# The attention of a four-layer kernel: a product cut in half around turns of probabilities, and the weighing put last in the step

## The chip, the cores and the metric

The kernel runs on one core of one Trainium2 chip. The metric is the device time of one execution in microseconds (us); less is better. All data are float32.

## The reference, cut to what matters

Input `x` has the shape (8, 512, 512): 8 sequences (called batches here) of 512 positions and 512 features. Three recurrent layers are added to it one after the other, then a causal attention with 16 heads of 32 features:

```
x = x + gated_recurrence(x, cond, ...)      # 512 steps in time
x = x + tanh_recurrence(x, cond, Wx1, Wh1, b1)
x = x + tanh_recurrence(x, cond, Wx2, Wh2, b2)
qkv = x @ c_attn_w + c_attn_b               # q, k, v: 512 features each
k, v = [k_image; k], [v_image; v]           # one further key and value, from cond
scores = q @ k.T / sqrt(32); causal: MASK_OUT = -10000 above the diagonal; + mask
out = softmax(scores) @ v                   # per head
x = x + out @ c_proj_w + c_proj_b
```

The change touches the attention alone.

## The kernel before, in words

The program has a setup, a scan that runs the three recurrences together in 548 steps (up to about 2820 us of the span), a short attention setup, and the attention, from about 2924 us to the end. Each engine has its own queue of instructions and runs it strictly in the order written; engines wait for one another by counting semaphores. That order is written out by hand in `attention`.

The attention's work is cut into 128 units, `UNITS`: batch `u` (8), group of four heads `hg` (4), block of 128 queries `qc` (4). Unit `i` has `qc = i % 4`; `l = i % 16` is its place in its batch. A unit with `qc` sees `qc + 1` blocks of keys. In step `i`, TensorE's queue holds, in this order:

1. `scores(i)` (L753): scores of unit `i`, four heads in four 32-row strips of the array, into banks 0 to 3. VectorE (`scores_of`) adds the mask and takes minima; ScalarE takes exponentials in step `i + 1` (`exps`, L847).
2. `turn(i - 2, 0, 2)`: the probabilities of unit `i - 2` are transposed, 128 x 128 at a time. One turn has `qc + 2` parts, which go to banks 4 and 5 in alternation. Part r up to `qc` is four transposes (L774). The last part transposes `shares` (the reciprocals of the sums, L779) and `extras` (L780), and for `qc` = 0 it also has a small product with the image's key (L759). ScalarE copies each part out (`keep_turn`, L860, and L866 and L870 for the last part) and counts `turn_kept`; a part waits until the one two before it is copied. The last part also waits for `sums_ready`, which VectorE gives in `sums_of` (L965, L969).
3. the first job of the step, `product(*jobs[0])`, if there is one: four matmuls (eight records of 512 columns) into bank 6, or for `rows` four transposes (L726). VectorE copies the result out in `keep` and counts `product_kept`. Every product waits until the one before it is kept, since all of them use bank 6.
4. `weigh(i - 3)` (L796, L802): values weighted by the transposed probabilities of unit `i - 3`, four heads in four 32-column strips, into bank 7. After `qc` = 3 VectorE multiplies bank 7 by the shares (L1035), which counts `weighed_kept`; products `proj` wait for that.
5. `turn(i - 2, 2, None)`: the remaining parts of the turn (none for `qc` = 0).
6. further jobs of the step.

ScalarE's order in a step is: copies of parts 0 and 1, exponentials of unit `i - 1`, copies of the remaining parts. At `l` = 9 it then makes weights of hidden keys for the next batch (`hidden_exps`, L878). VectorE's order is: scores of unit `i`, `keep` of each job, `sums_of(i - 1)`, and in steps with `i % 4 == 2` the multiplication L1035.

Which jobs a step has is a table by `l`:

```
OWN = {0: [("k", 1), ("v", 3)], 1: [("q", 1)], 2: [("hidden", 0)], 4: [("k", 2)], 5: [("q", 2)],
       8: [("k", 3)], 9: [("q", 3)]}
OF_LAST = {3: [("proj", 0)], 6: [("proj", 1)], 7: [("proj", 2)], 10: [("proj", 3)]}
ROWS_OF_LAST = {2: [("rows", 0)], 5: [("rows", 1)], 6: [("rows", 2)], 9: [("rows", 3)]}
OF_NEXT = {11: [("v", 0)], 12: [("k", 0)], 13: [("q", 0)], 14: [("v", 1)], 15: [("v", 2)]}
```

In batches 1 to 7, steps `l` = 0, 2, 5, 6 and 9 have two jobs. Batch 0 has no `proj` and no `rows`, the last batch has no jobs from `l` = 11 on. Product lines by kind: `k` and `q` L730, `v` L719, `hidden` L713 and L715, `proj` L736, `rows` L726. After unit 127, three more steps finish the turns and weighings; two of them also project the last batch (`project`, L736 and L740).

Of the kernel before, what the change touches and what calls it, by code (L numbers as in the profile page):

```python
# [25 lines left out]
P = 128  # L26
B, T, D = 8, 512, 512
KC = D // P
# [471 lines left out]
HG = 4  # L500
HPG = 4
HD = P // HPG
QC = T // P
PER = HG * QC
UNITS = B * PER
# [32 lines left out]
def unit(i):  # L538
    return i // PER, i % PER // QC, i % QC
# [111 lines left out]
def attention(nc, mem, sems, a, out):  # L651


    s = sems
# [8 lines left out]
    def image_of(i):  # L663

        return i // QC + 1 if i % QC == 0 and i // QC + 1 < B * HG else None

    def probs_blocks(i):
        u, hg, qc = unit(i)
        return [(g, k) for g in range(HPG) for k in range(qc + 1)]
# [8 lines left out]
    with nc.Block(no_gpsimd_drain=True) as block:  # L678

        @block.sync  # L680
        def _(sp):
            def load_mask(u):
                if u:
                    sp.wait_ge(s.mask_used, u)
                sp.dma_start(mem.mask_all[:, :], a["mask"][u, :].partition_broadcast(P)).then_inc(s.mask_in, 16)
                sp.dma_start(mem.mask_col[:, :], a["mask"][u, :].rearrange("(k p) -> p k", p=P),
                             allow_slow_non_contiguous=True).then_inc(s.mask_in, 16)

            load_mask(0)
            load_mask(1)  # L690
            for u in range(B):
                if u + 2 < B:
                    load_mask(u + 2)
                for tc in range(QC):
                    if u + 1 < B:
                        sp.wait_ge(s.product_kept, place[u, "proj", tc] + 1)
                    else:
                        sp.wait_ge(s.out_rows, tc + 1)
                    sp.dma_start(out[u, tc * P:(tc + 1) * P, :].rearrange("t (k c) -> t k c", k=KC),
                                 mem.X[:, :, u, tc * P:(tc + 1) * P]).then_inc(s.out_sent, 16)  # L700
            sp.wait_ge(s.out_sent, 16 * QC * B)

        @block.tensor
        def _(pe):
            def product(u, kind, c):
                n = place[u, kind, c]
                if n:
                    pe.wait_ge(s.product_kept, n)
                bank = mem.banks[6]
                if kind == "hidden":  # L710

                    pe.wait_ge(s.hidden_ready, u + 1)
                    pe.matmul(bank[:, :], mem.pick[:, u, :], mem.v_rows[:, :], start=True, stop=False)  # L713
                    for kc in range(1, QC):
                        mm = pe.matmul(bank[:, :], mem.hidden_w[:, kc - 1, :], mem.v[:, u % 2, kc, :],  # L715
                                       start=False, stop=(kc == QC - 1))
                elif kind == "v":
                    for k in range(KC):
                        mm = pe.matmul(bank[:, :], mem.X[:, k, u, c * P:(c + 1) * P],  # L719
                                       mem.w_qkv[:, k, 2 * D:3 * D], start=(k == 0), stop=(k == KC - 1))  # L720
                elif kind == "proj":
                    pe.wait_ge(s.weighed_kept, HG * (u + 1))
                    mm = project(bank, u, c, range(HG), False)
                elif kind == "rows":
                    for k in range(KC):
                        mm = pe.transpose(bank[:, k * P:(k + 1) * P], mem.X[:, k, u, c * P:(c + 1) * P], mem.ident[:, :])  # L726
                else:
                    at = (0 if kind == "q" else D) + c * P
                    for k in range(KC):
                        mm = pe.matmul(bank[:, :], mem.w_qkv[:, k, at:at + P], mem.X[:, k, u, :],  # L730
                                       start=(k == 0), stop=(k == KC - 1))
                mm.then_inc(s.product_done, 1)

            def project(bank, u, tc, groups, residual):
                for k in groups:
                    mm = pe.matmul(bank[:, :], mem.attnT[u % 2][:, k, tc * P:(tc + 1) * P],  # L736
                                   mem.w_proj[:, k, :], start=(k == 0), stop=(k == HG - 1), skip_group_check=True)
                if residual:
                    for k in range(KC):
                        mm = pe.matmul(bank[:, k * P:(k + 1) * P], mem.X[:, k, u, tc * P:(tc + 1) * P],  # L740
                                       mem.ident[:, :], start=False, stop=False, skip_group_check=True)
                return mm

            def scores(i):
                u, hg, qc = unit(i)
                keys = keys_of(qc)
                if qc == 0:
                    pe.wait_ge(s.product_kept, place[u, "q", hg] + 1)
                for g in range(HPG):
                    if i:  # L750
                        pe.wait_ge(s.scores_read, HPG * (i - 1) + g + 1)
                    rows = slice(HD * g, HD * (g + 1))
                    pe.matmul(mem.banks[g][:, 0:keys.stop - keys.start], mem.qT[rows, hg % 2, qc * P:(qc + 1) * P],  # L753
                              mem.kT[rows, hg % 2, keys], start=True, stop=True).then_inc(s.scores_done, 1)

            def image_products(bank, at, group):
                u, hg = group // HG, group % HG
                pe.wait_ge(s.product_kept, place[u, "q", hg] + 1)
                return pe.matmul(bank[:, at:at + HPG], mem.qT[:, hg % 2, T - P:T], mem.k_image[:, u, hg, :],  # L759
                                 start=True, stop=True, skip_group_check=True)  # L760

            def turn(v, first, last):
                u, hg, qc = unit(v)
                blocks = probs_blocks(v)
                for r in range(qc + 2)[first:last]:
                    q = ended[v] + r
                    if q >= 2:
                        pe.wait_ge(s.turn_kept, q - 1)
                    bank = mem.banks[4 + q % 2]
                    if r <= qc:  # L770
                        if r == 0:
                            pe.wait_ge(s.exps_done, HPG * (v + 1))
                        for x, (g, k) in enumerate(blocks[HPG * r:HPG * (r + 1)]):
                            mm = pe.transpose(bank[:, x * P:(x + 1) * P],  # L774
                                              mem.probs[qc][:, g, 1 + k * P:1 + (k + 1) * P], mem.ident[:, :])
                    else:
                        pe.wait_ge(s.sums_ready, v + 1)
                        pe.wait_ge(s.extras_in, v + 1)
                        pe.transpose(bank[:, P:2 * P], mem.shares[:, v % RING, :], mem.ident[:, :])  # L779
                        mm = pe.transpose(bank[0:EXTRAS * HPG, 0:P], mem.extras[:, v % RING, :], mem.ident[:, :])  # L780
                        if image_of(v) is not None:
                            mm = image_products(bank, 2 * P, image_of(v))
                    mm.then_inc(s.turned, 1)

            def weigh(v):
# [19 lines left out]
                mm.then_inc(s.weighed, 1)  # L805

            product(0, "k", 0)
            product(0, "q", 0)
            image_products(mem.banks[4], 0, 0).then_inc(s.image_made, 1)
            for job in HEAD_START[2:]:  # L810
                product(0, *job)
            pe.wait_ge(s.image_kept, 1)
            for i in range(UNITS + 3):
                if i < UNITS:
                    scores(i)
                if 2 <= i < UNITS + 2:
                    turn(i - 2, 0, 2)
                jobs = jobs_of(i) if i < UNITS else []
                if jobs:
                    product(*jobs[0])  # L820
                if i >= UNITS and i < UNITS + 2:
                    pe.wait_ge(s.scores_read, HPG * UNITS)
                    for tc in (0, 1) if i == UNITS else (2, 3):
                        project(mem.banks[tc], B - 1, tc, range(HG - 1), True)
                if i >= 3:
                    weigh(i - 3)
                if 2 <= i < UNITS + 2:
                    turn(i - 2, 2, None)
                for job in jobs[1:]:
                    product(*job)  # L830
            pe.wait_ge(s.weighed_kept, HG * B)
            for tc in range(QC):
                project(mem.banks[tc], B - 1, tc, [HG - 1], False).then_inc(s.projected, 1)
# [450 lines left out]
```

## Time and profile before

| | |
|---|---|
| Median of 3 runs | 3901.76 us (3895.54 to 3902.09) |
| Profiled execution, its own time | 3889.26 us |
| Its span, first to last instruction | 3887.5 us |
| Mean granted TensorE clock over the span | 0.993 |
| Busy share of the span: TensorE, VectorE, ScalarE | 97%, 61%, 28% |

The rows used further on are from this one execution. Times of rows count from the start of its span. TensorE's records come in two kinds: PE (matmuls and transposes) and PEld (loads of weights, which overlap). Durations of single matmul records contain the time in which results drain; successive records overlap, so what a run of records costs is the time from its start to the start of the next run.

### The profile page before, as it was taken

To read this page: it belongs to the slowest core of one execution; us is meant where nothing else is said; L and a number is where in the kernel's file an instruction comes from. 1 tells how busy PE (TensorE), PEld (TensorE's weight loads), DVE (VectorE), ACT (ScalarE), POOL (GpSimd) and SP (SyncE) were. 2 spreads that over 40 slices of the span, in tenths; PEclk is the share of its full clock that TensorE was granted. 3 is DMA by queue.
4 is the path that set the end of the run, shared out by engine and by line. 5 is a ranking of instruction groups with operands and counts; after the bars stand their busy time and mean duration, and the time that the engine had idled before them with its cause. 6 is when DMAs were issued, how large, how long until landed. Compare 5 with 4: busy or idle time off the path is not lost. (4 is left out here: it accounts for less than half of the span.)

```text
span 3887.5 us, 170553 instructions
## 1 busy us (share of the span) xinstructions
PE 3772.9 (97%) x77572; PEld 2491.0 (64%) x77572; DVE 2362.2 (61%) x8931; ACT 1101.2 (28%) x3961; POOL 36.8 (1%) x181
## 2 busy tenths in 40 slices
PE   7999999999999999999999999999868999999998
PEld 5777666667776666677766666677534555555555
DVE  4566666666666666666666666666535666766665
ACT  2221111111111111111111111111104555655565
POOL 0000000000000000000000000000000000000000
PEclk9999999999999999999999999999979999999999
DMA  4100000000000000000000000000100000000000
GB/s 170 31 4 3 3 3 3 3 4 3 3 3 3 3 3 4 3 3 3 3 3 4 3 3 3 3 3 3 68 1 7 12 9 12 15 12 12 13 9 20
DMA packets 34249, 46.64 MB, mean 12 GB/s; under 512 B 5819, under 2 KB 22251, under 8 KB 33526
## 3 DMA queue, kind: packets, MB, share of 16 engines
q1 hardware_dynamic: 31222, 29.43, 2.4%
q8 instruction: 610, 9.99, 1.1%
q10 hardware_dynamic: 2304, 6.29, 0.4%
q14 instruction: 113, 0.93, 0.1%
HBM read 27.33 MB, written 8.39 MB: 9 GB/s over the span
## 5 line engine op out<-in xcount | busy, mean ns | idle before, releaser
L189 PE MATMUL bank<-wh,h 128*16 128x256 f32 (+1 forms) x16960 | 987.7, 374 | 32.3 <-ACT h L238 32.3
L167 PE MATMUL bank<-wh,h 128*8 128x256 f32 x16352 | 976.1, 379 | 9.0 <-DVE h L361 9.0
L189 PEld LDWEIGHTS bank<-wh,h 128*16 128x16 f32 (+1 forms) x16960 | 490.2, 97 | 339.6 <-ACT h L238 45.3
L167 PEld LDWEIGHTS bank<-wh,h 128*8 128x8 f32 x16352 | 444.8, 90 | 345.8 <-DVE h L361 20.0
L333 DVE STREAM_TRANSPOSE tp<-bank 128x256 f32<-128x256 f32 x512 | 230.2, 450 | 607.0 <-PE bank L167 605.3
L173 PE MATMUL bank<-wh,h 128*8 128x128 f32 x16352 | 540.0, 273 | 0.0
L173 PEld LDWEIGHTS bank<-wh,h 128*8 128x8 f32 x16352 | 447.1, 90 | 108.2
L243 ACT ACTIVATE gates_sb<-pre_sb 128x32 f32<-128x32 f32 x512 | 117.3, 229 | 1207.7 <-DVE pre_sb L335 1207.7
L208 PE MATMUL bank<-first,w_qkv 128*32 128x128 f32 x11904 | 393.1, 273 | 0.0
L208 PEld LDWEIGHTS bank<-first,w_qkv 128*32 128x32 f32 x11904 | 339.9, 110 | 64.3
L238 ACT ACTIVATE h<-sum 128x64 f32<-128x64 f32 (+1 forms) x530 | 135.0, 255 | 779.5 <-DVE sum L285 779.5
L275 DVE STREAM_TRANSPOSE tp<-bank 128x256 f32<-128x256 f32 (+1 forms) x530 | 233.4, 440 | 129.7 <-PE bank L189 62.5
L299 DVE TENSOR_SCALAR xw<-bank,biasT 128x128 f32<-128x128 f32 x628 | 208.1, 348 | 158.3 <-PE bank L208 124.3
L847 ACT ACTIVATE probs<-probs,neg_max 128x385 f32<-128x385 f32 (+3 forms) x512 | 280.1, 553 | 0.0
L860 ACT COPY probsT<-bank 128x512 f32<-128x512 f32 x320 | 175.0, 588 | 333.7 <-PE bank L774 333.7
L208 PE MATMUL bank<-stage,wx 128*32 128x128 f32 x8192 | 247.9, 273 | 2.2 <-issue 2.2
L208 PEld LDWEIGHTS bank<-stage,wx 128*32 128x32 f32 x8192 | 229.1, 110 | 24.8 <-issue 2.9
L730 PE MATMUL bank<-X,w_qkv 128*128 128x512 f32 x512 | 233.0, 598 | 10.0 <-PEq L100 6.5
L943 DVE CUSTOM_DVE_ANT_0 probs<-bank,addends 128x385 f32<-128x385 f32 (+3 forms) x512 | 217.8, 482 | 31.6 <-PE bank L753 30.4
L340 DVE STREAM_TRANSPOSE tp<-bank 128x128 f32<-128x128 f32 x512 | 162.3, 317 | 79.8 <-PE bank L173 74.2
L774 PE MATMUL bank<-ident,probs 128*128 128x128 f32 x1280 | 184.0, 283 | 8.0 <-ACT probs L847 6.7
L774 PEld LDWEIGHTS bank<-ident,probs 128*128 128x128 f32 x1280 | 137.4, 142 | 78.4 <-issue 55.1
(146 smaller groups left out, 3148.6 us busy)
## 6 DMA issues: line engine op xcount, KB each, us to landing
xrows<-in_x_dram SPq DMA_DIRECT2D x32, 256.0 KB, 2.9
out_dram<-X SPq DMA_DIRECT2D x32, 256.0 KB, 2.6
w_qkv<-in_L_cond_c_attn_w_dram SPq DMA_DIRECT2D x1, 3072.0 KB, 17.7
w_qkv<-in_L_cond_w_W_dram ACTq DMA_DIRECT2D x4, 512.0 KB, 7.6
wh<-in_L_cond_w_W_dram ACTq DMA_DIRECT2D x4, 512.0 KB, 13.4
wx<-in_L_cond_Wx_dram SPq DMA_DIRECT2D x2, 1024.0 KB, 7.2
wh<-in_L_cond_Wh_dram SPq DMA_DIRECT2D x2, 1024.0 KB, 10.0
mask_all<-in_mask_Bx1x1xS_ff_dram SPq DMA_DIRECT2D x8, 256.0 KB, 3.2
```

What stands on the lines that cost most here:

```text
L167: mm = pe.matmul(mem.ps0[32 * j:32 * j + B, 0:2 * P], state[:, k, :], columns_of(mem.wh0[:, k, 0:3:2, :], j), start=(k == 0), stop=(k == K ...
L173: mm = pe.matmul(mem.ps0o[32 * j:32 * j + B, 0:P], state[:, k, :], columns_of(mem.wh0[:, k, 1:2, :], j), start=(k == 0), stop=(k == KC - 1))
L189: mm = pe.matmul(mem.ps12[32 * j:32 * j + B * len(ls), P * l0:P * l1], h12[:, k, (n - 1) % HR, l0:l1, :].rearrange("p l b -> p (l b)"), co ...
L208: mm = pe.matmul(mem.fillps[n % 2][32 * j:32 * (j + 1), f * N:(f + 1) * N], mem.wx[layer][:, k, at:at + 32], rows, start=(k == 0), stop=(k ...
L275: nc.vector.transpose(mem.tp12[:, P * l0:P * l1], mem.ps12[:, P * l0:P * l1]).then_inc(s.turned12, 1)
L299: ins = nc.vector.tensor_scalar(dst, mem.fillps[n % 2][:, f * N:(f + 1) * N].rearrange("p (t b) -> p t b", b=B), mem.biasT[:, bias:bias + ...
L333: nc.vector.transpose(mem.tp0[:, 0:2 * P], mem.ps0[:, 0:2 * P]).then_inc(s.turned0, 1)
L730: mm = pe.matmul(bank[:, :], mem.w_qkv[:, k, at:at + P], mem.X[:, k, u, :], start=(k == 0), stop=(k == KC - 1))
L774: mm = pe.transpose(bank[:, x * P:(x + 1) * P], mem.probs[qc][:, g, 1 + k * P:1 + (k + 1) * P], mem.ident[:, :])
L847: nc.scalar.activation(row, row, ACT.Exp, bias=mem.neg_max[:, slot, g:g + 1], scale=-1.0, accum_out=mem.sums[:, slot, g:g + 1]).then_inc(s ...
L860: nc.scalar.copy(mem.probsT[v % 2][:, HPG * r * P:HPG * (r + 1) * P], bank[:, :]).then_inc(s.turn_kept, 1)
L943: nc.vector.tensor_tensor_reduce(out=mem.probs[qc][:, g, keys], in0=mem.banks[g][:, 0:m], in1=mem.addends[:, TRI[qc]:TRI[qc] + m], scale=1 ...
```

## The change: what it does

The order of TensorE's queue within a step is changed; no other engine's code is. `product` gets a parameter `part`, a slice of its four matmuls: its waits stand ahead of the first matmul, its count behind the last. The matmuls themselves are the same as before (`proj` is written out in `product` instead of calling `project`). The step then has this order: `scores(i)`, parts 0 and 1 of the turn, the first half of the first job (two of its four matmuls), parts 2 and 3 of the turn, the second half of the first job, the projection of the last batch (in the two steps that have it), part 4 of the turn, the further jobs, and last `weigh(i - 3)`.

```
             def product(u, kind, c, part=slice(0, KC)):
                 n = place[u, kind, c]
-                if n:
+                if n and part.start == 0:
                     pe.wait_ge(s.product_kept, n)
...
+                if kind == "proj" and part.start == 0:
+                    pe.wait_ge(s.weighed_kept, HG * (u + 1))
+                at = (0 if kind == "q" else D) + c * P
+                for k in range(KC)[part]:
+                    first, last = k == 0, k == KC - 1
...
+                    else:
+                        mm = pe.matmul(bank[:, :], mem.w_qkv[:, k, at:at + P], mem.X[:, k, u, :], start=first, stop=last)
+                if last:
+                    mm.then_inc(s.product_done, 1)
...
                     turn(i - 2, 0, 2)
                 jobs = jobs_of(i) if i < UNITS else []
                 if jobs:
-                    product(*jobs[0])
+                    product(*jobs[0], slice(0, 2))
+                if 2 <= i < UNITS + 2:
+                    turn(i - 2, 2, 4)
+                if jobs:
+                    product(*jobs[0], slice(2, KC))
                 if i >= UNITS and i < UNITS + 2:
                     pe.wait_ge(s.scores_read, HPG * UNITS)
                     for tc in (0, 1) if i == UNITS else (2, 3):
                         project(mem.banks[tc], B - 1, tc, range(HG - 1), True)
+                if 2 <= i < UNITS + 2:
+                    turn(i - 2, 4, None)
+                for job in jobs[1:]:
+                    product(*job)
                 if i >= 3:
                     weigh(i - 3)
-                if 2 <= i < UNITS + 2:
-                    turn(i - 2, 2, None)
-                for job in jobs[1:]:
-                    product(*job)
```

## Rows read from the trace of the kernel before

**Rows 1.** Busy time by engine in one batch: start:end, length, engines, granted clock, DMA.

```profile
3161.60:3278.80 117.20, 114.80 (x931) 62.54 (x931) 78.96 (x243) 69.75 (x229) 3.70 (x20) 1.00 0.05 12
```

**Rows 2.** TensorE's timeline, a step with two jobs: start, duration, line, records, idle before.

```profile
3278.58 0.27 PE L780 MATMUL bank<-ident,extras 128*8 128x128 f32 x1
3278.79 0.50 PE L753 MATMUL bank<-kT,qT 32*128 32x129 f32 x8
3279.22 1.10 PE L774 MATMUL bank<-ident,probs 128*128 128x128 f32 x8
3280.16 3.60 PE L730 MATMUL bank<-X,w_qkv 128*128 128x512 f32 x8
3283.69 0.43 PE L796 MATMUL bank<-probs_extra,v_extra 128*32 128x128 f32 x8
...
3284.48 0.66 PE L774 MATMUL bank<-ident,probs 128*128 128x128 f32 x4
3284.97 0.27 PE L779 MATMUL bank<-ident,shares 128*128 128x128 f32 x1
...
3285.19 3.60 PE L719 MATMUL bank<-w_qkv,X 128*128 128x512 f32 x8
```

**Rows 3.** Timeline of all engines, steps `l` = 3, 5 and 6 of a batch.

```profile
3305.03 1.09 PE L774 MATMUL bank<-ident,probs 128*128 128x128 f32 x8
...
3306.57 3.67 PE L736 MATMUL bank<-wh 128*128 128x512 f32 x8 [0.44 <-DVE wh L1035]
...
3323.73 1.09 PE L774 MATMUL bank<-ident,probs 128*128 128x128 f32 x8
3324.42 1.07 ACT L860 COPY probsT<-bank 128x512 f32<-128x512 f32 x2 [2.62 <-PE bank L774]
...
3325.06 0.33 PE L779 MATMUL bank<-ident,shares 128*128 128x128 f32 x1 [0.24 <-ACT probsT L860]
...
3325.34 0.60 PE L726 MATMUL bank<-ident,X 128*128 128x128 f32 x4
...
3325.87 0.93 PE L753 MATMUL bank<-kT,qT 32*128 32x385 f32 x8
...
3326.73 0.66 PE L774 MATMUL bank<-ident,probs 128*128 128x128 f32 x4
3326.83 0.95 DVE L969 RECIPROCAL shares<-sums 128x128 f32<-128x128 f32 x1
...
3327.88 0.30 PE L779 MATMUL bank<-ident,shares 128*128 128x128 f32 x1 [0.50 <-issue]
```

**Rows 4.** Who waited for whom in the attention: us in total, times, longest us.

```profile
PE bank L779 <- ACT probsT L860: 8.3, 32, 0.8
...
PE bank L736 <- DVE wh L1035: 3.9, 8, 0.8
```

**Rows 5.** TensorE's timeline in batch 0, step `l` = 11.

```profile
3011.70 1.07 PE L774 MATMUL bank<-ident,probs 128*128 128x128 f32 x8 [1.84 <-ACT probs L847]
```

**Rows 6.** Timeline at the attention's start, products that follow one another.

```profile
2933.26 3.70 PE L719 MATMUL bank<-w_qkv,X 128*128 128x512 f32 x8 [0.78 <-DVE v L913]
...
2937.75 3.70 PE L719 MATMUL bank<-w_qkv,X 128*128 128x512 f32 x8 [0.78 <-DVE v L913]
...
2942.23 3.70 PE L730 MATMUL bank<-X,w_qkv 128*128 128x512 f32 x8 [0.35 <-DVE v L913]
...
2946.84 3.70 PE L719 MATMUL bank<-w_qkv,X 128*128 128x512 f32 x8 [0.91 <-DVE kT L907]
```

**Rows 7.** Timeline, last projection: products next to 128-column matmuls by the identity.

```profile
3857.05 2.74 PE L736 MATMUL bank<-wh 128*128 128x512 f32 x6
...
3859.63 1.05 PE L740 MATMUL bank<-ident,X 128*128 128x128 f32 x8
...
3860.52 2.74 PE L736 MATMUL bank<-wh 128*128 128x512 f32 x6
```

**Rows 8.** VectorE's timeline, step `l` = 0: first instruction of `keep` for job `k`.

```profile
3283.79 0.15 DVE L906 COPY kT<-k_column 128x1 f32<-128x1 f32 x1 [0.66 <-PE bank L730]
```

More of the change, by code:

```diff
@@ L704, in _, with product @@
         def _(pe):
-            def product(u, kind, c):
+            def product(u, kind, c, part=slice(0, KC)):
                 n = place[u, kind, c]
-                if n:
+                if n and part.start == 0:
                     pe.wait_ge(s.product_kept, n)
                 bank = mem.banks[6]
-                if kind == "hidden":
+                if kind == "hidden" and part.start == 0:
                     pe.wait_ge(s.hidden_ready, u + 1)
[L713 to L718, printed above, removed]
-                        mm = pe.matmul(bank[:, :], mem.X[:, k, u, c * P:(c + 1) * P],
[L720 to L725, printed above, removed]
-                        mm = pe.transpose(bank[:, k * P:(k + 1) * P], mem.X[:, k, u, c * P:(c + 1) * P], mem.ident[:, :])
[L727 to L732, printed above, removed]
@@ new lines, in product @@
+                if kind == "proj" and part.start == 0:
[3 more added lines that the diff above has]
+                    first, last = k == 0, k == KC - 1
+                    if kind == "hidden" and k == 0:
+                        mm = pe.matmul(bank[:, :], mem.pick[:, u, :], mem.v_rows[:, :], start=first, stop=last)
+                    elif kind == "hidden":
+                        mm = pe.matmul(bank[:, :], mem.hidden_w[:, k - 1, :], mem.v[:, u % 2, k, :], start=first, stop=last)
+                    elif kind == "v":
+                        mm = pe.matmul(bank[:, :], mem.X[:, k, u, c * P:(c + 1) * P],
+                                       mem.w_qkv[:, k, 2 * D:3 * D], start=first, stop=last)
+                    elif kind == "proj":
+                        mm = pe.matmul(bank[:, :], mem.attnT[u % 2][:, k, c * P:(c + 1) * P], mem.w_proj[:, k, :],
+                                       start=first, stop=last)
+                    elif kind == "rows":
+                        mm = pe.transpose(bank[:, k * P:(k + 1) * P], mem.X[:, k, u, c * P:(c + 1) * P], mem.ident[:, :])
+                    else:
+                        mm = pe.matmul(bank[:, :], mem.w_qkv[:, k, at:at + P], mem.X[:, k, u, :], start=first, stop=last)
```

## The prediction, on record before the changed kernel ran

> **What bounds the kernel now.** I read the busy time by windows first: in a batch of the attention TensorE has work recorded for 114.80 of 117.20 us at a granted clock of 1.00 (the 2.4 GHz level), VectorE for 79, ScalarE for 70 [rows 1]. So TensorE's queue sets the pace, and what a change of its order is worth is read from that queue: from the start of one run of records to the start of the next, since a record's own duration hides waits and overlaps. Then I read TensorE's timeline step by step, and the waits. The scan and the setup are not touched. A measurement of this kernel can tell about 0.2%, or 7.8 us, from no change.
>
> Prices from the timeline. Six records of 512 columns take 2.58 us until a run of 128-column records starts, so 0.43 each; eight of 128 columns take 0.89, so 0.11 each [rows 7]. A whole product is thus 3.44 us and half of one 1.72. Against these, every change between the full array and the strips that scores and weighing use shows two extras [rows 2]. The product before the weighing takes 3.53 to the next start, 0.09 over 3.44; the transpose L780 ahead of scores takes 0.21, while L779 and L780 ahead of a full-array product take 0.22 together: 0.10 on leaving. And four transposes behind a weighing take 0.49, eight behind scores 0.94: the four more cost 0.45, so 0.05 is extra on entering. One change of mode that goes away is worth 0.15 us.
>
> **Gain 1: fewer changes of mode.** Before, a step goes full, weighing, full, scores, full. With the weighing last, it goes full, weighing, scores, full: one return to the full array less. This holds wherever something stood between weighing and scores: 14 of 16 steps of a batch (not `l` = 10 and 14, where `qc` of the turn is 0 and no second job exists). Batches 1 to 6 have 84 of these, batch 0 has 8 in steps with a product, the last batch 10: 102 x 0.15 = 15.3 us.
>
> The Trainium skill, TensorEngine Tiling (Array Packing), Key Properties, says that changing the tiling mode, other than the tile, drains the engine. By that rule the boundaries that the split makes inside the full array cost nothing, and the sum below stays at 9.3 us; at the price of a mode change they would turn it into 3.9 us more. The trace agrees with the rule for products next to identity matmuls [rows 7], and no run here shows transposes inside a product.
>
> **Gain 2: the last part of the longest turn stops waiting.** For `qc` = 3 parts 2 and 3 run back to back and part 4 needs the copy of part 2: from L774 at 3323.73 to L779 at 3325.06 is 1.33 us where 0.93 (eight at 0.11 and 0.05) is work, and L779 behind the wait takes 0.17 in place of 0.11 [rows 2, 3]. That is 0.46 us; the waits list shows it 32 times [rows 4]. Afterwards half a product (1.72) stands between part 3 and part 4. Does ScalarE get there in time? It copies parts 2 and 3 only after its exponentials. It had been free for 2.62 us when part 2 came, since 3321.80 [rows 3]. Moving parts 2 and 3 ahead of half a product, a mode change and a weighing (1.72 + 0.09 + about 1.0: it takes 0.79 with two blocks of keys [rows 2], and here there are three) puts their start at 3320.9, part 4 at 0.87 + 1.72 later, 3323.5; the copy of part 2 (0.59, half of the pair's 1.07 and its overlap) is done at 3322.4. So the wait goes, with 1.1 us to spare. Steps `l` = 1, 5, 9, 13: 24 in batches 1 to 6, 3 each in the first and last: 30 x 0.46 = 13.8 us.
>
> **Gain 3: VectorE's chain after a `rows` job.** `rows` moves ahead of the weighing, so what VectorE does behind it starts earlier. At `l` = 6 and 10 the shares of part 1 wait for `sums_of` (L969, 3326.83 + 0.95 = 3327.78), which stands behind the copy of the `rows` job of `l` = 5 or 9: L774 to L779 takes 1.15, not 0.49, and L779 0.03 more [rows 2, 3]. From the end of `rows` (the next start, 3325.87) to L779 is 2.0 us. Afterwards PE itself fills 1.0 (weighing), 0.86 (scores, up to 3326.73) and 0.49, 2.35 in all: no wait. 14 x 0.69 = 9.7 us. At `l` = 3, `proj` waits for L1035 in the same way: 1.54 from L774 to L736 against 0.94, and a product that starts out of a wait takes 0.07 longer [rows 3]; the list has 8 such waits with the last one of the program, which stays [rows 4]. The weighing now covers it: 7 x 0.67 = 4.7 us.
>
> **Gain 4, small.** In batch 0 at `l` = 11, TensorE waits 1.84 us for exponentials [rows 5]. These stand on ScalarE behind `hidden_exps`, which stands behind the copy of the last part of step 9. That part now comes ahead of the weighing. I take 1.2 of the 1.84 (bounds 0 and 1.84).
>
> **Loss: second products lose their cover.** All products use bank 6, and the second job needs the first one's copy. Before, weighing and the rest of the turn stood between; now they are directly next to one another except for part 4. The attention's start shows products in a row: 2933.26 to 2937.75 is 4.49 us, 1.05 over 3.44; where the first is a `k` (two instructions in `keep`), 2942.23 to 2946.84 is 4.61, 1.17 over [rows 6]. At `l` = 0 the first job is `k` and parts 2 and 3 have gone into its middle: 1.17. At `l` = 2 and 6 the turn has no part left: 1.05 each. At `l` = 5 and 9 part 4 (0.22 from L779 to the next product [rows 2]) covers some, and the copy of `q` is 0.06 longer by my estimate from the two differences above: 0.89 each. Together 5.05 us a batch, in batches 1 to 7: 35.4 us.
>
> A rule speaks against this part of the edit: the Trainium skill, Perfetto Trace Analysis, Matmuls, says that independent groups should rotate through PSUM banks, so that copying one out overlaps the next. The trace agrees: with one bank it shows 1.05 to 1.17 us of stall for each pair [rows 6]. By the rule alone, with no cover from part 4, the loss would be 7 x (1.17 + 4 x 1.05) = 37.6 us, and the sum 7.1.
>
> **Parts that I cost at nothing.** The split itself adds no instruction. Its boundaries (product, transposes, product) occur in 88 steps; the nearest rows, product and identity matmul in both directions, show 0.02 us at most [rows 7]. I take nothing; the other bound is the price of a change of mode, 0.15 a step, 13.2 us. A gain from them I exclude, since the records stay as they are. The later weighing delays L1035 and ScalarE's overwriting of the probabilities by at most the step's rest; both are asked for behind the next scores and two parts, 1.4 us or more later. Steps without products (four in batch 0, the last eight) wait for ScalarE's exponentials either way, and the weighing that moves behind a wait at one of them comes back as a shorter end: some 1 us in either direction, in the range only.
>
> **Sum.** 15.3 + 13.8 + 9.7 + 4.7 + 1.2 - 35.4 = 9.3 us less. From the profiled execution's 3889.26 that is 3880.0. It lay 12.5 below the median of the runs shown; with the same distance the median becomes 3892.5 us, 0.24% less. Note how this comes about: gains of 44.7 and a loss of 35.4 nearly cancel.
>
> **The rivals.**
>
> 1. *The boundaries cost a change of mode each* (or transposes don't stream into an open product). For it: no row has the pair. Against it: identity matmuls of the same shape enter and leave for 0.02 [rows 7]. 13.2 us back: 3.9 more than before, 3905.7. No change that can be measured.
> 2. *ScalarE still comes late for part 4,* because the copies of parts 2 and 3 are behind the exponentials. For it: that order stands in its queue. Against it: the 1.1 us to spare. Gain 2 falls to the mode's share already counted, 13.8 back: 3906.3, no change.
> 3. *Slower: VectorE isn't there when the first product ends.* Its queue has the scores of the step ahead of `keep`; with less time behind each product, `sums_of` reaches further into the next step. Each of the 35 pairs would then wait longer than the 1.05. At `l` = 0 VectorE had stood idle for only 0.66 us before that copy [rows 8]. Against it: parts 2 and 3 now lengthen the product's own time by as much. The gain is lost from 0.27 us more at each pair, and it is slower by over 0.2% from 0.49; with 0.66 more, 23.1 us, it is 13.8 over before: 3915.6.
> 4. *The second products are hidden after all* in part, if the copy's end overlaps the first half of what follows. With half the loss, 17.7 more gain: 3874.8. Against it: every row of rows 6 shows the wait in full.
>
> **How the numbers follow.** The forecast 0.65, rival 1 0.13, rival 2 0.07, rival 3 0.10, rival 4 0.05. The forecast's own range is plus or minus 5 us (steps without products, runs that differ by 6 among themselves): 3887.5 to 3897.5, with about three quarters of its chance below the 3893.9 that counts as faster. Faster: 0.65 x 0.77 + 0.05 = 0.55. Same: the rest of the forecast, 0.15, and rivals 1 and 2, 0.35 together. Slower 0.10. The range that leaves out 2 in 10 runs from 3885 to below rival 1's full price: 3903.
>
> **What would show it.** Right: no wait of L779 for L860 in steps with a product; L774 to L779 at 0.49 for `qc` = 0; `proj` at `l` = 3 without a wait; new waits of bank 6 for VectorE, 35 of about 1 us, on the second jobs; a batch of about 116.3 us (14 x 0.15 + 4 x 0.46 + 0.67 + 2 x 0.69 - 5.05 = 0.94 less than 117.20). Steps with one job and a long turn (`l` = 1, 13) become 0.61 shorter, steps `l` = 0 and 2 about 1 us longer. Wrong: over 0.43 from a product's last record of a half to the transposes (rival 1), ScalarE's copies later than part 4 (rival 2), idle gaps over 1.2 us at second jobs (rival 3).

## The result, and the profile after

The changed kernel takes 3887.03 us (median of 12 runs, 3878.56 to 3889.8), the kernel before in the same comparison 3895.28 us (12 runs, 3890.29 to 3902.09). The ratio is 0.9974, 95% interval 0.9966 to 0.9983: 0.26% faster, about 10 us; the medians differ by 8.25. Forecast were 0.24% and 9.3 us. The profiled execution of the changed kernel took 3883.66 us, its span 3881.9. One of the six runs of e4 further down took 4803.5 us at a mean granted clock of 0.775; it counts in e4's median (3869.46 without it) but not in its ratio.

The busy time by windows of the kernel after follows: batch 0, the batch in the middle (it answers to [rows 1]), the end from step 123, two steps of batch 0. Columns: start:end, length, PE, PEld, DVE, ACT and POOL busy, granted clock, DMA share, GB/s.

```profile
2939.97:3042.97 103.00, 97.96 (x754) 53.58 (x753) 70.64 (x228) 61.63 (x209) 3.71 (x19) 0.95 0.00 1
3159.03:3275.10 116.07, 112.35 (x932) 62.74 (x929) 79.22 (x244) 68.81 (x229) 3.54 (x20) 1.00 0.04 13
3822.67:3881.90 59.23, 46.69 (x422) 29.48 (x418) 25.44 (x70) 28.74 (x87) 1.63 (x7) 0.91 0.08 24
...
2953.54:2961.58 8.04, 7.53 (x25) 3.10 (x25) 4.51 (x13) 3.22 (x13) 0.32 (x2) 0.79 0.00 0
2989.25:2999.00 9.75, 9.43 (x57) 5.51 (x55) 5.90 (x22) 7.68 (x24) 0.75 (x2) 0.82 0.01 2
```

The same stretches of the kernel before:

```profile
2941.38:3044.41 103.03, 96.00 (x754) 52.28 (x753) 71.32 (x229) 61.59 (x207) 3.71 (x19) 0.98 0.01 1
3830.94:3887.47 56.53, 44.41 (x422) 27.87 (x418) 25.44 (x70) 28.75 (x87) 1.62 (x7) 0.97 0.09 25
...
2954.95:2961.29 6.34, 5.82 (x25) 2.53 (x25) 4.51 (x13) 3.22 (x13) 0.32 (x2) 1.00 0.00 0
2989.90:2997.77 7.87, 7.62 (x56) 4.49 (x55) 6.32 (x24) 6.35 (x20) 0.75 (x2) 1.00 0.00 0
```

So the 5.57 us between the two spans split as follows: attention's start -1.41 (work that the change doesn't touch), batch 0 -0.03, batch 1 up to step 123 -6.83 (786.53 to 779.70), the end +2.70. In batch 0 and at the end the granted clock differs as well. In the middle the clock is 1.00 on both sides, and there the steps can be set against the forecast one by one. Distances between the starts of successive scores (L753), batch in the middle, `l` = 0 to 15:

| `l` | 0 | 1 | 2 | 3 | 4 | 5 | 6 | 7 | 8 | 9 | 10 | 11 | 12 | 13 | 14 | 15 |
|---|---|---|---|---|---|---|---|---|---|---|---|---|---|---|---|---|
| before | 9.93 | 7.82 | 7.43 | 7.15 | 6.49 | 8.26 | 7.83 | 6.47 | 6.49 | 8.26 | 7.24 | 6.47 | 6.49 | 7.82 | 6.55 | 6.47 |
| after | 10.95 | 7.21 | 8.28 | 6.33 | 6.34 | 8.49 | 7.99 | 6.33 | 6.34 | 8.49 | 6.55 | 6.33 | 6.34 | 7.21 | 6.55 | 6.33 |
| change | +1.02 | -.61 | +.85 | -.82 | -.15 | +.23 | +.16 | -.14 | -.15 | +.23 | -.69 | -.14 | -.15 | -.61 | 0 | -.14 |
| forecast | +1.02 | -.61 | +.90 | -.82 | -.15 | +.28 | +.21 | -.15 | -.15 | +.28 | -.69 | -.15 | -.15 | -.61 | 0 | -.15 |

The batch is 1.13 us shorter; 0.94 was forecast. TensorE's timeline of the kernel after shows how: first step 11 of batch 0 (it answers to [rows 5]), then step `l` = 0 of a batch in the middle (to [rows 2, 6, 8]), then steps `l` = 5 and 6 (to [rows 3]).

```profile
3011.31 0.96 PE L774 MATMUL bank<-ident,probs 128*128 128x128 f32 x7 [0.83 <-ACT probs L851]
...
3276.46 1.88 PE L730 MATMUL bank<-X,w_qkv 128*128 128x512 f32 x4
3278.18 0.60 PE L774 MATMUL bank<-ident,probs 128*128 128x128 f32 x4
3278.62 0.27 PE L779 MATMUL bank<-ident,shares 128*128 128x128 f32 x1
...
3278.84 1.88 PE L730 MATMUL bank<-X,w_qkv 128*128 128x512 f32 x4
3281.62 3.70 PE L722 MATMUL bank<-w_qkv,X 128*128 128x512 f32 x8 [0.91 <-DVE kT L911]
...
3318.38 1.88 PE L730 MATMUL bank<-X,w_qkv 128*128 128x512 f32 x4
3320.10 0.27 PE L779 MATMUL bank<-ident,shares 128*128 128x128 f32 x1
...
3321.10 0.66 PE L728 MATMUL bank<-ident,X 128*128 128x128 f32 x4 [0.63 <-DVE qT L914]
...
3323.56 0.66 PE L774 MATMUL bank<-ident,probs 128*128 128x128 f32 x4
3324.05 0.27 PE L779 MATMUL bank<-ident,shares 128*128 128x128 f32 x1
```

Half a product takes 1.72 us to the next start (a first half from 3276.46 to 3278.18, a second one from 3318.38 to 3320.10), the four transposes behind a first half 0.44, L779 and L780 ahead of a second half 0.22: the boundaries inside a product cost nothing. L779 follows the half product without idle time, and at `l` = 6 it follows L774 after 0.49, both as forecast. The second jobs wait: 0.91 for the copy of `k` at `l` = 0, 0.63 behind part 4 at `l` = 5. Who waited for whom in the attention of the kernel after (us in total, times, longest; it answers to [rows 4]):

```profile
PE bank L728 <- DVE qT L914: 8.8, 14, 0.6
PE bank L722 <- DVE kT L911: 7.2, 8, 0.9
PE bank L728 <- DVE v_extra L919: 5.5, 7, 0.8
PE bank L728 <- DVE X L927: 5.5, 7, 0.8
PE bank L779 <- ACT probsT L864: 2.7, 5, 1.5
PE bank L736 <- DVE wh L1039: 0.8, 1, 0.8
```

L722 is product `v`, L728 the transposes of `rows`. The 32 waits of L779 for ScalarE have become 5, the 8 of L736 have become 1, and four kinds of wait of second jobs are new (14 + 8 + 7 + 7; one of the 8 was there before, at the attention's start [rows 6]).

### The profile page after: what moved, and what is told of

It reads as the page before. It is cut to its first block and busy times, and to the rows that moved or that the text cites. A ratio compares the mean times of both kernels' runs of the same rounds, so it can differ in the third digit from the quotient of the medians.

```text
span 3881.9 us, 170553 instructions
## 1 busy us (share of the span) xinstructions
PE 3761.1 (97%) x77572; PEld 2496.2 (64%) x77572; DVE 2366.2 (61%) x8931; ACT 1094.7 (28%) x3961; POOL 35.7 (1%) x181
## 5 line engine op out<-in xcount | busy, mean ns | idle before, releaser
L730 PE MATMUL bank<-X,w_qkv 128*128 128x512 f32 x512 | 246.1, 605 | 8.6 <-PEq L100 6.5
L774 PEld LDWEIGHTS bank<-ident,probs 128*128 128x128 f32 x1280 | 143.9, 143 | 98.0 <-issue 90.6
L774 PE MATMUL bank<-ident,probs 128*128 128x128 f32 x1280 | 181.8, 282 | 7.8 <-ACT probs L851 6.0
```

Of the source, the lines that this page charges most:

```text
L774: mm = pe.transpose(bank[:, x * P:(x + 1) * P], mem.probs[qc][:, g, 1 + k * P:1 + (k + 1) * P], mem.ident[:, :])
```

## The experiments

All comparisons are in five rounds against the kernel before on the same chip: e1 to e4 share one set of its runs (median 3895.61), e5 to e7 another (3894.3). Edits are given against the changed kernel. The first four ask what each part is worth where the clock doesn't interfere, the last three where batch 0's gain and the end went. Totals contain work ahead of the attention that no edit touches: the attention's first scores start at 2939.97 us in the profile of the changed kernel, at 2941.38 before, and at up to 2948.85 in the others (e2). From there to the end of the span the profiles show 946.1 us before, 941.9 for the changed kernel, and for e1 to e7 933.8, 930.4, 908.8, 925.5, 933.8, 939.5 and 907.5.

**e1: weighing last, products whole.** The split is undone; parts 2 to 4 stand together behind the whole first job.

```
-                    product(*jobs[0], slice(0, 2))
-                if 2 <= i < UNITS + 2:
-                    turn(i - 2, 2, 4)
-                if jobs:
-                    product(*jobs[0], slice(2, KC))
+                    product(*jobs[0], slice(0, KC))
...
-                    turn(i - 2, 4, None)
+                    turn(i - 2, 2, None)
```

> The weighing is last in the step, the first product stays whole; parts 2 to 4 of the turn follow it. Theory A (the account by prices: 0.15 us for a change of mode, 1.05 to 1.17 us for a second product without cover, 0.46 us for part 4 behind ScalarE): a batch takes 115.6 us, less than the changed kernel's 116.07 and than 117.20 before, because parts 2 and 3 cover some of the wait for bank 6 (step l = 0 about 10.3 us against 10.95, l = 5 and 9 about 8.1 against 8.49), while part 4 waits again (l = 1 and 13 about 7.7 against 7.21). Time about 10 us below the kernel before, ratio 0.997. Theory B (the split is what pays, the place of the weighing is worth nothing): a batch stays at 117.2 us or more, ratio 1.000.

Measured: 3880.24 us, ratio 0.9960 (0.9944 to 0.9976), the batch 115.52. Busy time by windows of the same batch, then TensorE's timeline at `l` = 0 and 1, then the waits of e1:

```profile
3274.63:3390.15 115.52, 112.74 (x932) 63.54 (x928) 79.48 (x245) 69.77 (x230) 3.64 (x20) 1.00 0.05 13
```

```profile
3280.50 3.70 PE L722 MATMUL bank<-w_qkv,X 128*128 128x512 f32 x8 [0.25 <-DVE kT L907]
...
3289.93 1.04 PE L774 MATMUL bank<-ident,probs 128*128 128x128 f32 x8
3291.21 0.33 PE L779 MATMUL bank<-ident,shares 128*128 128x128 f32 x1 [0.24 <-ACT probsT L860]
```

```profile
PE bank L779 <- ACT probsT L860: 10.1, 36, 1.5
```

Both sides of the split are in these rows. Without it the wait of L779 is back (36 times; 7.67 against 7.21 us at `l` = 1). But the rest of the turn again stands behind the first job and covers part of its copy: the wait at `l` = 0 falls from 0.91 to 0.25, and steps 0, 5 and 9 are 0.66, 0.39 and 0.39 shorter than with the split. Together -0.55 a batch: with the weighing last, the split costs a little more than it brings. Theory B, by which the place of the weighing is worth nothing, is excluded: the batch isn't 117.2.

**e2: split kept, weighing ahead of part 4.**

```
+                if i >= 3:
+                    weigh(i - 3)
                 if 2 <= i < UNITS + 2:
                     turn(i - 2, 4, None)
                 for job in jobs[1:]:
                     product(*job)
-                if i >= 3:
-                    weigh(i - 3)
```

> The first product is in two halves around parts 2 and 3; the weighing follows it directly, ahead of part 4 and of the second job. Theory A: the second jobs keep their cover, and where nothing stands behind the weighing the change of mode goes too: a batch takes about 114.6 us (l = 0 10.2, l = 1 and 13 7.36, l = 5 and 9 7.8, l = 6 7.83 and l = 10 7.24 with their waits for shares as before), time about 17 us below the kernel before, ratio 0.9955: better than the full change. Theory C (the weighing's place is what pays, the split is worth nothing): a batch at about 117 us, ratio 1.000.

Measured: 3877.77 us, ratio 0.9957 (0.9942 to 0.9973), the batch 114.53. Windows of the batch, then the timeline at `l` = 0 and 1, then the waits, all of e2:

```profile
3282.37:3396.90 114.53, 112.97 (x932) 62.47 (x928) 78.84 (x244) 68.80 (x229) 3.70 (x20) 1.00 0.05 13
```

```profile
3288.16 0.62 PE L802 MATMUL bank<-probsT,v 128*32 128x128 f32 x16
3288.89 3.70 PE L722 MATMUL bank<-w_qkv,X 128*128 128x512 f32 x8
...
3298.75 0.84 PE L802 MATMUL bank<-probsT,v 128*32 128x128 f32 x24
3299.52 0.33 PE L779 MATMUL bank<-ident,shares 128*128 128x128 f32 x1
```

```profile
PE bank L779 <- issue: 7.0, 14, 0.5
PE bank L725 <- DVE wh L1039: 3.1, 7, 0.4
```

The second job now follows a weighing and shows no wait; the change of mode is back (7.36 at `l` = 1), and so are the waits at `l` = 6, 10 (14 times) and 3 (7 times). The weighing is worth more between the jobs than at the end of the step. Theory C, by which the split is worth nothing, is excluded.

**e3: each step in the order that it needs, and VectorE's order too.** Second jobs come behind the weighing; the first of two jobs stays whole where `l` is a multiple of 4. Steps without a product keep the old order. VectorE copies out the second job only behind the sums and L1035.

```
+                whole = len(jobs) > 1 and i % QC == 0
...
-                    product(*jobs[0], slice(0, 2))
+                    product(*jobs[0], slice(0, KC if whole else 2))
...
-                for job in jobs[1:]:
-                    product(*job)
                 if i >= 3:
                     weigh(i - 3)
+                if not jobs and 2 <= i < UNITS + 2:
+                    turn(i - 2, 2, None)
+                for job in jobs[1:]:
+                    product(*job)
...
-                    for job in jobs_of(i):
+                    for job in jobs_of(i)[:1]:
                         keep(*job)
...
+                for job in jobs_of(i)[1:] if i < UNITS else []:
+                    keep(*job)
```

> The order built from the account: weighing ahead of the second job where there is one, otherwise last; the product split except where k and v share a step; VectorE makes sums and the multiplication L1035 ahead of the copy of the second job; steps without a product as before the change. Theory A: no wait of L779 at l = 6 and 10, none of proj at l = 3, none of the second jobs: a batch takes about 112.0 us (l = 0 9.9, l = 2 7.4, l = 3 6.3, l = 5 and 9 7.8, l = 6 7.1, l = 10 6.55), time about 36 us below the kernel before, ratio 0.991. Rival D (once these go, VectorE or ScalarE, at 79 and 70 us of a batch, hold TensorE up elsewhere): a batch stays above 114 us, ratio above 0.995.

**e4: e3's TensorE queue alone,** VectorE's order as before.

> As the run before, but with VectorE's order as in the kernel before. Theory A: the chain of VectorE behind a rows job comes back: L779 waits about 0.7 us at l = 6 and 10, proj 0.6 us at l = 3, a batch takes about 114.0 us, time about 22 us below the kernel before, ratio 0.9945. Rival E (these waits had another cause than VectorE's order): a batch as in the run before, 112.0 us.

Measured: e3 3856.26 us, ratio 0.9897 (0.9880 to 0.9914), batch 111.99; e4 3871.07 us, ratio 0.9935 (0.9916 to 0.9954), batch 114.06. Windows of the batch and the timeline at `l` = 5 and 6 in e3, then the same views of e4:

```profile
3270.85:3382.84 111.99, 111.99 (x933) 62.80 (x929) 79.08 (x244) 68.92 (x229) 3.54 (x20) 1.00 0.05 13
```

```profile
3314.57 0.84 PE L802 MATMUL bank<-probsT,v 128*32 128x128 f32 x24
3315.34 0.66 PE L728 MATMUL bank<-ident,X 128*128 128x128 f32 x4
...
3316.78 0.66 PE L774 MATMUL bank<-ident,probs 128*128 128x128 f32 x4
3317.27 0.27 PE L779 MATMUL bank<-ident,shares 128*128 128x128 f32 x1
```

```profile
3274.89:3388.95 114.06, 112.61 (x932) 62.80 (x928) 78.72 (x244) 69.16 (x229) 3.70 (x20) 1.00 0.05 13
```

```profile
3321.51 0.66 PE L774 MATMUL bank<-ident,probs 128*128 128x128 f32 x4
3322.67 0.30 PE L779 MATMUL bank<-ident,shares 128*128 128x128 f32 x1 [0.50 <-issue]
```

In e3 TensorE's records show no idle time in the batch: 111.99 of 111.99. From e4 to e3 steps 3, 6 and 10 become 0.67, 0.69 and 0.69 us shorter, which is VectorE's order; gain 3 of the prediction could be had from VectorE's queue as well. From after to e3 steps 0, 2, 5, 6 and 9 become 0.98, 0.86, 0.70, 0.85 and 0.70 shorter, which is the loss at second jobs less one change of mode. Rivals D and E are excluded by the two batches. e3 is 1.0% faster than before; only e7, which adds to it, is as fast.

**e5: two matmuls more at the end of steps 3 and 7 of batch 0.** Their result is not read; they add work and nothing else is changed.

```
+            def fill(i):
+                n = 5 + sum(len(jobs_of(j)) for j in range(i))
+                pe.wait_ge(s.product_kept, n)
+                for k in range(2):
+                    pe.matmul(mem.banks[6][:, :], mem.w_qkv[:, k, 0:P], mem.X[:, k, 0, :], start=(k == 0), stop=(k == 1))
...
+                if i in (3, 7):
+                    fill(i)
```

> The changed kernel, and at the end of steps 3 and 7 of batch 0, where TensorE waits anyway, two idle-time matmuls of 512 columns whose result is overwritten unread (1.72 us at full clock). Theory F (batch 0 gave back its gain to the granted clock: three stretches of 3.4 us at the lower level where the kernel before had one): steps 4 and 8 get fewer such stretches, step 8 falls from 9.75 to about 8 us, batch 0 takes about 101 us instead of 103.0, time about 2 us below the changed kernel. Rival G (the place of those stretches is unrelated to TensorE's idle time in these steps): as many stretches, batch 0 at 103 us or longer by up to the filler's 3.4.

Measured: 3879.55 us, ratio 0.9966 (0.9952 to 0.9979). Batch 0 and the end from step 123, by windows:

```profile
2947.77:3045.97 98.20, 94.33 (x762) 51.35 (x761) 70.67 (x228) 61.26 (x209) 3.69 (x19) 1.00 0.01 1
3825.65:3881.55 55.90, 42.63 (x422) 26.54 (x418) 25.44 (x70) 28.48 (x87) 1.63 (x7) 1.00 0.09 25
```

Steps 3 and 7 became 1.91 and 1.89 longer, steps 4 and 8 behind them 3.51 and 3.41 shorter (9.85 to 6.34, 9.75 to 6.34). About half of that is time moved and not won: the added matmuls stand where TensorE otherwise waited for exponentials. TensorE's timeline of e5 at the end of step 3 and in step 4:

```profile
2971.04 1.98 PE L738 MATMUL bank<-X,w_qkv 128*128 128x512 f32 x4
...
2973.39 1.09 PE L780 MATMUL bank<-ident,probs 128*128 128x128 f32 x8
```

In the changed kernel these transposes of step 4 started behind a wait of 0.73 us, 2.22 behind the start of the scores; here they start without one, 0.44 behind it. From these transposes to the end of the step it is 5.90 us where it was 7.63, with the clock at 1.00 in place of 0.83; this 1.73 is what the clock gave back. So steps 3 and 4 together are 1.60 shorter than in the changed kernel, steps 7 and 8 together 1.52. Step 2, ahead of the first addition, was also at the full clock here (6.34 against 8.04), and that 1.70 isn't the filler's. With the clock at 1.00 throughout, batch 0 is 4.83 us shorter than before's, although it does more: 3.26 in steps 5, 9, 11, 12, 13 and 15, and 1.58 in steps 3 and 4 together, since step 4 had run at the lower clock in the kernel before as well (10.14 us at 0.83). Steps 7 and 8 together take what they took before (12.48 against 12.47). So in this execution theory F came true in batch 0 and rival G didn't. In the total it can't be seen: the interval of the ratio overlaps with the changed kernel's, and the attention of e5's profile started 7.80 us later than the changed kernel's.

**e6: the old order in steps without products,** where part 4 and the weighing stand as in the kernel before.

```
-                if 2 <= i < UNITS + 2:
+                if jobs and i >= 2:
                     turn(i - 2, 2, 4)
...
-                if 2 <= i < UNITS + 2:
+                if jobs and i >= 2:
                     turn(i - 2, 4, None)
...
                 if i >= 3:
                     weigh(i - 3)
+                if not jobs and 2 <= i < UNITS + 2:
+                    turn(i - 2, 2, None)
```

> The changed kernel with the old order (weighing ahead of the turn's remaining parts) in the steps that have no product: four in batch 0, the last eight of the program. Theory H (in those steps the weighing moved behind a wait for ScalarE and is the loss at the end): step 125 falls from 7.51 to about 6.0 us, step 123 from 3.40 to 3.04, the stretch from step 123 on from 59.3 to about 56.5 us, time about 3 us below the changed kernel. Rival (the end is longer only by granted clock): steps 123 and 125 as in the changed kernel.

Measured: 3888.69 us, ratio 0.9986 (0.9977 to 0.9995). Two stretches of the end (steps 123 to 125, the rest) by windows:

```profile
3828.67:3844.84 16.17, 12.52 (x142) 8.62 (x138) 11.53 (x38) 13.05 (x40) 0.56 (x3) 0.89 0.06 19
3844.84:3887.10 42.26, 33.25 (x281) 20.38 (x280) 13.91 (x33) 15.78 (x48) 1.06 (x4) 0.96 0.09 26
```

Theory H, that the order alone had made the end longer, explains only a part of it: the end is 58.43 us, not about 56.5. Step 123 fell from 3.40 to 3.04 as expected, step 125 from 7.52 to 6.60 and not to 6.0. Steps 123 to 125 together lost 1.0 of the 1.4 (17.20 to 16.17; before 15.82), and what follows took 42.26 where it had taken 42.03. The attention as a whole is some 2.4 us shorter than the changed kernel's; that its profiled execution is longer all the same (span 3887.2 us against 3881.9) comes from ahead of the attention, where the first scores start 7.76 us later. The intervals of the two ratios overlap.

**e7: e3 with the added matmuls of e5.**

> The order built from the account (third run) with the same idle-time matmuls at the end of steps 3 and 7 of batch 0. Theory F: step 8 falls from 9.35 to about 8 us, batch 0 from 101.2 to about 99.5, a batch stays at 112.0, time about 2 us below the third run, ratio to the kernel before about 0.989. Rival G: batch 0 at 101 us or longer, ratio 0.990 or above.

Measured: 3857.21 us, ratio 0.9906 (0.9892 to 0.9919), no better than e3. Batch 0 and the end by windows (in e3 they took 101.19 and 56.38):

```profile
2948.39:3048.35 99.96, 95.59 (x762) 51.90 (x761) 70.67 (x228) 61.25 (x209) 3.69 (x19) 0.98 0.01 1
3799.49:3855.80 56.31, 44.40 (x422) 27.78 (x418) 25.45 (x70) 28.73 (x87) 1.63 (x7) 0.97 0.09 25
```

Step 8 behind the second addition took 6.34 us again, steps 3 and 4 together 1.64 less than in e3, steps 7 and 8 together 1.28 less. But step 2 took 8.04 us, as in the changed kernel, where e3 had 6.34. Batch 0 came out near the 99.5 of theory F, the total didn't: 1.2 us of batch 0 don't show in a median of runs that differ by 5.

## Why the prediction was right, and which term wasn't

*Gain 1, changes of mode.* Right: 0.14 to 0.15 less in every step that had only this, and e2, which puts the second return back, loses 0.15 again at `l` = 1.

*Gain 2, the wait for ScalarE.* Right: 0.46 beside the change of mode at `l` = 1 and 13, and e1 takes exactly that away. Rival 2 is excluded: the five waits that are left lie in steps without a product.

*Gain 3, VectorE's chain.* Right in size (0.69 and 0.67 beside the steps' change of mode), and e4 against e3 shows that its cause is the place of the second copy in VectorE's queue.

*Gain 4.* Right in the cause, a little too large: 0.83 us of waiting is left of 1.84, which is 1.01 in place of 1.2; the step is 1.16 shorter with its change of mode. In e2, where the last part of step 9 stands behind the weighing again, the whole wait is back:

```profile
3021.50 1.07 PE L774 MATMUL bank<-ident,probs 128*128 128x128 f32 x8 [1.85 <-ACT probs L851]
```

*Loss at second products.* Slightly too large: 1.17 at `l` = 0 held, the four others were 0.05 less each. That is 0.2 of the 5.05 us a batch and makes the batch 116.07 instead of 116.3. Rival 3 is excluded by the waits, none of which is above 0.91 us, rival 4 by the losses, 4.85 of 5.05. The Trainium skill, Perfetto Trace Analysis, Matmuls, says that independent groups of matmuls should rotate through PSUM banks, so that copying one out overlaps the next. The trace agrees for products next to one another in one bank, which wait 0.6 to 0.9 us here. e3, which has the one bank still but a weighing between the products, has none of these 35 waits.

*Boundaries at no cost.* Right: 1.72 and 0.44 in the timeline. Rival 1 is excluded. The Trainium skill, TensorEngine Tiling (Array Packing), Key Properties, says that a change of the tiling mode drains the engine. The trace agrees with the prediction's use of it: transposes on the full array inside an open product show no such cost.

*What the sum missed: the granted clock, and the steps without products.* For steps without products the prediction had "some 1 us in either direction", in the range only; for a change of the granted clock it had no term. The sum counted 3.8 us of gains in batch 0, 5.5 from there to step 123 and nothing at the end. The profiled executions show 0.03, 6.83 and a loss of 2.70: 4.2 us of the attention where 9.3 were summed. Two things make up the difference in batch 0 and at the end.

First, the granted clock. Most of the gains of batch 0 are there: steps 5, 9, 11, 12, 13 and 15 are 3.28 us shorter together. But steps 2 and 8 had a granted clock of 0.79 and 0.82 where before had 1.00, and took 1.70 and 1.88 more, 3.58 in all (step 7 ahead of the latter gave back 0.35). Neither is a step without a product. Step 8 took 9.35 to 9.75 us in after, e2, e3, e4 and e6, 8.06 in e1, and 6.34 in the two kernels with matmuls added ahead of it, where its wait for exponentials is filled too. In step 7 ahead of it TensorE was busy for 3.35 of 4.25 us in after; before it was busy for 3.25 of 4.59 and stayed at 1.00 in step 8, so idle time just ahead doesn't decide it alone. The clock differs at the end too. Windows of the kernel after around the start of the last projection, then of the kernel before:

```profile
3842.76:3849.20 6.44, 3.52 (x38) 1.98 (x35) 5.58 (x17) 5.55 (x20) 0.40 (x3) 0.95 0.00 0
3849.20:3852.36 3.16, 3.15 (x15) 2.72 (x15) 1.52 (x3) 2.17 (x6) 0.48 (x1) 0.50 0.00 0
3852.36:3856.43 4.07, 4.07 (x7) 1.73 (x7) 1.18 (x2) 3.41 (x11) 0.19 (x1) 0.63 0.01 4
```

```profile
3849.65:3856.09 6.44, 3.45 (x38) 1.98 (x35) 5.58 (x17) 5.55 (x20) 0.40 (x3) 1.00 0.00 0
...
3857.05:3859.63 2.58, 2.58 (x9) 1.15 (x8) 0.59 (x1) 2.58 (x8) 0.00 (x0) 1.00 0.03 6
```

The last step up to the exponentials takes 6.44 in both. Then the clock is at 0.50, the 1.2 GHz level, and the first six matmuls of the projection take 4.07 where they took 2.58 [rows 7]. In the kernel before the clock was low elsewhere in the end (step 124 at 0.75; the whole is 0.97). What follows step 127's exponentials is 1.32 us longer than before.

Second, the order itself: in step 125 the weighing now stands behind a wait for ScalarE of 1.55 us (the longest in the list) and no longer inside it. Steps 123 to 125 took 17.20 against 15.82, with step 124 at 0.73 and 0.75: 1.38. With the clock at 1.00 (e5) they took 16.40, 0.6 more than before's with its slow step. e6, with the old order there, took 1.0 back. So the order costs between 0.6 and 1.4, about the term's "1 us", and always as a loss. Why the clock falls in one execution and not in another stays open: e6 still had 0.96 in the rest of the end, and e5's end with the new order was shorter than before's.

The profiled pair is one execution of each kernel. Without its differences of the clock the rows add up to some 9 us by my estimate: 6.83 in the middle, 3.3 in batch 0, less 0.6 to 1.4 at the end. The runs fit this: straight lines of time against mean clock, through the 12 runs of the changed kernel and the 27 runs of the kernel before beside the experiments, lie 9.9 us apart at 0.990. That the sum of 9.3 is so near is in part luck, as two misses offset each other: the middle gained 1.3 us more than was summed, since the loss at second jobs was smaller, and the end lost what the sum didn't count. The forecast median of 3892.5 was 5.5 too high for another reason: it started from the three runs shown ahead, whose median is 6.5 us above that of all twelve.

## What to carry to other kernels

An instruction that fills TensorE's queue between two users of one buffer is cover, and moving it moves the wait: before moving the weighing, list for each step what the second product stands behind, and give each kind of step its own order, as e3 does, rather than one order for all. When a wait is on a copy, look also at the queue of the engine that makes the copy; 2.07 of e3's 5.21 us a batch came from the place of one copy in VectorE's order. And price only stretches with equal granted clock against each other: here two steps of batch 0, at 0.79 and 0.82 in place of 1.00, took 3.58 us more and hid the gain of the others.

## What the runs showed of the hardware

The same kernel's time goes with the mean granted clock of its execution: the changed kernel's runs go from 3878.56 us at 0.993 to 3889.26 and 3889.8 at 0.988 (about 2.2 us for each 0.001), the kernel before's from 3886.03 at 0.994 to 3904.76 at 0.987 (2.7). This is as large as the effect under study. Much of it can lie ahead of the change: over the nine profiles the attention's first scores start between 2939.97 and 2948.85 us, and the granted clock from 2850 us to there was 0.75 in the earliest (the changed kernel) and 0.65 in the latest (e2).

Also not expected by the prediction: work added to TensorE can leave a stretch shorter. With two matmuls more at the end of a step that was followed by waits, that step and the next were 1.5 to 1.6 us shorter together, the latter at a granted clock of 1.00 in place of 0.83 and 0.82 (e5).
